# Attention block with split-precision matmuls: probabilities scored two units ahead instead of one

## The diff under test

Scores run two units ahead of the attended unit (`AHEAD = 2`) and not one, on every engine, and the squares in DRAM have four slots and not two. SyncE saves unit n+2 after the loads of unit n. The projections of a head come one segment earlier, so the order of the results, of the weight loads, of the statistics and of the next image's normalisation is shifted with them. In a segment, ScalarE rounds the first loaded pair before exponentials 2 and 3 of the unit ahead, GpSimd subtracts for that pair between scalings 1 and 2, and VectorE finishes one ring result after each of the first three transposes.

```diff
@@ -38,26 +38,27 @@
 
 
 NEXT = HEADS
+AHEAD = 2
 FIRST_RESULTS = [("mean", 0, 0), ("variance", 0, 0), ("k", 0, 0), ("k", 0, 1), ("q", 0, 0),
-                 ("vt", 0, 0), ("vt", 0, 1), ("q", 0, 1), ("tv", 0, 0), ("tv", 0, 1)]
+                 ("vt", 0, 0), ("vt", 0, 1), ("q", 0, 1), ("k", 1, 0), ("k", 1, 1), ("q", 1, 0),
+                 ("tv", 0, 0), ("tv", 0, 1)]
 
 
 def segment(s, last):
-    h = s // 2
-    if last and s >= 6:
-        return {6: [("tv", 3, 0), ("tv", 3, 1)], 7: [("project", 0, m) for m in range(CC)],
-                8: [("project", 1, m) for m in range(CC)]}[s]
-    keys = [("k", h + 1, 0), ("k", h + 1, 1), ("q", h + 1, 0)]
-    turned = [("tv", h, 0), ("tv", h, 1)]
-    if s == 0:
-        return keys
-    if s == 8:
+
+    turned = [("tv", s // 2, 0), ("tv", s // 2, 1)] if s % 2 == 0 and s > 0 and not (last and s == UNITS) else []
+    if s == UNITS:
         return turned + [("project", 1, m) for m in range(CC)]
-    if s % 2 == 0:
-        return turned + ([("variance", 0, 0)] if s == 4 and not last else []) + keys
-    mean = [("mean", 0, 0)] if s == 3 and not last else []
-    queries = [("vt", h + 1, 0), ("vt", h + 1, 1), ("q", h + 1, 1)]
-    return mean + queries + ([("project", 0, m) for m in range(CC)] if s == 7 else [])
+    h = (s + 3) // 2
+    if last and h >= HEADS:
+        keys = []
+    elif s % 2:
+        keys = [("k", h, 0), ("k", h, 1), ("q", h, 0)]
+    else:
+        keys = [("q", h, 1), ("vt", h, 0), ("vt", h, 1)]
+    before = [("mean", 0, 0)] if s == 3 and not last else []
+    after = [("variance", 0, 0)] if s == 3 and not last else []
+    return turned + before + keys + after + ([("project", 0, m) for m in range(CC)] if s == 7 else [])
 
 
 def in_order(last):
@@ -290,7 +291,7 @@
             def save_blocks(n):
                 for a in range(GROUPS):
                     sp.dma_start(
-                        squares[n % 2, :, a, :].rearrange("(g j) n -> j g n", g=GROUPS),
+                        squares[n % 4, :, a, :].rearrange("(g j) n -> j g n", g=GROUPS),
                         blocks[a * SQ:(a + 1) * SQ, :, :, :].rearrange("p g c n -> p g (c n)"),
                     ).then_inc(blocks_saved[n % 2], DMA_DONE)
 
@@ -298,7 +299,7 @@
                 tiles = slice(i * TILES, (i + 1) * TILES)
                 sp.dma_start(
                     turned[:, :, tiles, :].rearrange("p a c n -> p a (c n)").bitcast(F32),
-                    squares[n % 2, :, :, i * HALF:(i + 1) * HALF],
+                    squares[n % 4, :, :, i * HALF:(i + 1) * HALF],
                 ).then_inc(turned_landed[i][n % 2], DMA_DONE)
 
             sp.wait_ge(blocks_ready, TILES)
@@ -306,6 +307,9 @@
             sp.wait_ge(blocks_saved[0], SAVED)
             load_turned(0, 0)
             load_turned(1, 0)
+            for n in (1, 2):
+                sp.wait_ge(blocks_ready, TILES * (n + 1))
+                save_blocks(n)
             sp.wait_ge(w_saved, 4 * DMA_DONE)
             sp.wait_ge(w_loaded[0], DMA_DONE)
             sp.wait_ge(w_loaded[1], DMA_DONE)
@@ -337,23 +341,22 @@
                     if n == UNITS:
                         for m in range(CC):
                             store(m, 0)
+                        for m in range(CC):
+                            load_rows(m, 0)
                     if n < UNITS or not last:
-                        sp.wait_ge(blocks_ready, TILES * UNITS * b + TILES * (n + 1))
-                        save_blocks(n)
                         sp.wait_ge(blocks_saved[n % 2], saved_by(b, n))
                         sp.sem_inc(sp_turn, 1)
                         sp.wait_ge(attend_done, PAIRS * (UNITS * b + n - 1) + 2)
                         load_turned(0, n)
-                    if n == UNITS:
-                        for m in range(CC):
-                            load_rows(m, 0)
-                    if n < UNITS or not last:
                         sp.wait_ge(attend_done, PAIRS * (UNITS * b + n))
                         load_turned(1, n)
-                    if n == 2:
-                        load_weights(3, place.count(("q", 1, 1)))
-                    if n in (4, 6) and not last:
-                        load_weights(n // 2 + 2, place.count(("q", n // 2, 1)))
+                    if n == 1:
+                        load_weights(3, place.count(("vt", 1, 1)))
+                    if n in (3, 5) and not last:
+                        load_weights((n + 5) // 2, place.count(("vt", (n + 1) // 2, 1)))
+                    if n + AHEAD < UNITS or not last:
+                        sp.wait_ge(blocks_ready, TILES * UNITS * b + TILES * (n + AHEAD + 1))
+                        save_blocks(n + AHEAD)
                 for m in range(CC):
                     store(m, 1)
                 if not last:
...
             def batch(b, last):
                 for s in range(1, UNITS + 1):
-                    here, ahead = UNITS * b + s, UNITS * b + s + 1
-                    scored = s < UNITS - 1 or not last
+                    here, ahead = UNITS * b + s, UNITS * b + s + AHEAD
+                    scored = s + AHEAD < UNITS or not last
                     attends = s < UNITS or not last
                     if scored:
-                        for t in range(TILES):
-                            scale(ahead, t)
+                        scale(ahead, 0)
+                        scale(ahead, 1)
                     if attends:
                         low_part(here, 0)
+                    if scored:
+                        scale(ahead, 2)
+                        scale(ahead, 3)
+                    if attends:
                         low_part(here, 1)
-                    if s == 5 and not last:
+                    if s == 4 and not last:
                         normalise(2)
                     if attends:
                         low_part(here, 2)
                         low_part(here, 3)
-                    if s == 4 and not last:
+                    if s == 3 and not last:
                         gains(b + 1)
                         normalise(0)
                         normalise(1)
-                    if s == 5 and not last:
+                    if s == 4 and not last:
                         normalise(3)
 
             with pool.Fori(0, BATCHES - 1) as b:
...
                 for s in range(1, UNITS + 1):
-                    ahead = UNITS * b + s + 1
-                    scored = s < UNITS - 1 or not last
+                    ahead = UNITS * b + s + AHEAD
+                    scored = s + AHEAD < UNITS or not last
                     attends = s < UNITS or not last
                     split = [r for r in segment(s, last) if two_parts(r)]
                     if scored:
                         exponential(ahead, 0)
                         exponential(ahead, 1)
                     o_part(b, s - 1)
-                    if s % 2 == 0 and split:
+                    while split and split[0][0] == "tv":
                         high(place, split.pop(0))
-                        high(place, split.pop(0))
+                    if attends:
+                        high_part(b, s, 0)
                     if scored:
                         exponential(ahead, 2)
                         exponential(ahead, 3)
                     if attends:
-                        high_part(b, s, 0)
                         high_part(b, s, 1)
-                    if len(split) > 1:
+                    if split:
                         high(place, split.pop(0))
                     if attends:
                         high_part(b, s, 2)
-                    if len(split) > 1:
+                    if split:
                         high(place, split.pop(0))
                     if attends:
                         high_part(b, s, 3)
                     for result in split:
                         high(place, result)
-                    if s == 5 and not last:
-                        act.wait_ge(ring_ready, place.count(("q", 3, 1)))
+                    if s == 4 and not last:
+                        act.wait_ge(ring_ready, place.count(("vt", 3, 1)))
                         for c in range(CC):
                             y_part(b + 1, c)
 
...
+                    def finish_next():
+                        result = results.pop(0)
+                        if result[0] == "mean":
+                            whole_mean(b + 1, place)
+                        elif result[0] == "variance":
+                            whole_variance(b + 1, place)
+                        else:
+                            finish(place, result, b)
+
                     if scored:
                         maximum(ahead, 0)
                         maximum(ahead, 1)
@@ -706,38 +725,29 @@
                         inverse(ahead, 1)
                     o_part(b, s - 1)
                     while results and results[0][0] == "tv":
-                        finish(place, results.pop(0))
+                        finish_next()
                     if scored:
```

(112 more changed lines are left out.)

## The computation

```python
mean = jnp.mean(x, axis=(1, 2, 3), keepdims=True)
var = jnp.var(x, axis=(1, 2, 3), keepdims=True)
y = (x - mean) / jnp.sqrt(var + EPS)
y = y * gn_weight[None, :, None, None] + gn_bias[None, :, None, None]
y = y.reshape(b, c, s).transpose(0, 2, 1)            # b=16, c=512, s=1024
q, k, v = jnp.split(y @ qkv_w.T + qkv_b, 3, axis=-1)  # then 4 heads of 128
attn = jax.nn.softmax(jnp.einsum('bhqd,bhkd->bhqk', q, k) * scale, axis=-1)
o = jnp.einsum('bhqk,bhkd->bhqd', attn, v)
o = o.transpose(0, 2, 1, 3).reshape(b, s, c) @ out_w.T + out_b
return x + o.transpose(0, 2, 1).reshape(b, c, h, w)
```

## Baseline

| what | value |
|---|---|
| median of 3 runs | 3380.39 us (3376.43 to 3386.6) |
| the profiled execution, its own time | 3382.85 us |
| span of the profile | 3381.1 us, 40014 instructions |
| TensorE (PE) busy | 3016.6 us, 89%, 12864 matmuls |
| VectorE (DVE), GpSimd (POOL), ScalarE (ACT) busy | 2055.0, 1929.4, 1490.3 us |
| mean granted TensorE clock | 0.953 |
| DMA | 748.57 MB, mean 221 GB/s, 72.2% of 16 engines' span |

### Profiler output for the unedited kernel

The page is one execution under the profiler, slowest core; times in us unless marked ns, Lnnn a source line. Parts: engine busy times, 40 slices in busy tenths (PEclk is TensorE's granted clock), DMA queues, the critical chain, the costliest instruction groups (busy, mean ns, idle before and its releaser), DMA issues.

```text
span 3381.1 us, 40014 instructions
## 1 busy us (share of the span) xinstructions
PE 3016.6 (89%) x12864; PEld 2438.1 (72%) x12864; DVE 2055.0 (61%) x2581; ACT 1490.3 (44%) x2126; POOL 1929.4 (57%) x1130
## 2 busy tenths in 40 slices
PE   6988898898998888988889888998899989899997
PEld 4777677776777767776777767777777777777775
DVE  5665656656566564656656656566565656656563
ACT  4544434445354353444535445353453534534453
POOL 4664656556465474655646556465564655647464
PEclk9999999999999999999999999999999999999999
DMA  7767777676776777767777676776767767677676
GB/s 275 226 187 249 220 218 229 187 250 212 238 221 189 253 207 239 220 187 253 207 240 223 192 243 200 243 229 190 243 206 241 223 192 242 207 251 218 203 215 183
DMA packets 265852, 748.57 MB, mean 221 GB/s; under 512 B 18720, under 2 KB 18720, under 8 KB 257312
## 3 DMA queue, kind: packets, MB, share of 16 engines
q1 hardware_dynamic: 265488, 745.61, 72.2%
q10 hardware_dynamic: 144, 0.01, 0.0%
HBM read 437.27 MB, written 308.28 MB: 221 GB/s over the span
## 4 chain that ended last, share of the span: by engine, by line
PE 38%; DMA 21%; issue 11%; DVE 10%; POOL 10%; ACT 5%; SPq 4%; DVEq 0%; POOLq 0%; ACTq 0%
PE ring L757 17%; DMA squares_dram<-blocks 12%; PE attended L757 11%; PE bank L757 10%; POOL turned L402 7%; DMA turned<-squares_dram 6%; DVE blocks L613 4%; SPq L292 4%; DMA rows<-x_dram 3%; ACT turned_hi L490 3%; DVE neg_max L605 2%; POOL x_in L391 2%; DVE rows L639 1%; ACT probs L484 1%; DVE v_lo L628 1%
## 5 line engine op out<-in xcount | busy, mean ns | idle before, releaser
L402 POOL TENSOR_TENSOR turned<-turned,turned_hi 128x1024 fp32r<-128x1024 f32 x512 | 1239.4, 2452 | 424.0 <-ACT turned_hi L490 423.9
L396 POOL TENSOR_SCALAR probs<-probs,row_scale 128x1024 f32<-128x1024 f32 x512 | 577.0, 1128 | 988.3 <-DVE row_scale L609 983.1
L757 PE MATMUL ring<-y_hi,w_now 128*128 128x512 f32 x3072 | 984.7, 395 | 44.1 <-DVEq L642 27.2
L484 ACT ACTIVATE probs<-bank,neg_max 128x1024 f32<-128x1024 f32 x512 | 572.2, 1118 | 1023.0 <-DVE neg_max L605 1022.7
L605 DVE TENSOR_REDUCE neg_max<-bank 128x1 f32<-128x1024 f32 x512 | 619.4, 1221 | 273.1 <-PE bank L757 252.2
L490 ACT ACTIVATE turned_hi<-turned 128x1024 fp32r<-128x1024 f32 x512 | 518.5, 1052 | 534.4 <-DMA turned<-squares_dram 534.2
L757 PEld LDWEIGHTS ring<-y_hi,w_now 128*128 128x128 f32 x3072 | 584.9, 190 | 174.0 <-issue 49.7
L613 DVE STREAM_TRANSPOSE blocks<-probs 128x1024 f32<-128x1024 f32 x512 | 618.6, 1228 | 38.7 <-DMA squares_dram<-blocks 28.0
L757 PE MATMUL attended<-turned_hi,v_hi 128*128 128x512 f32 x1024 | 437.0, 427 | 217.7 <-POOL turned L402 216.0
L757 PE MATMUL ring<-y_lo,w_now 128*128 128x512 f32 x1536 | 604.5, 394 | 0.0
L757 PE MATMUL bank<-k_hi,q_hi 128*128 128x512 f32 x1024 | 421.3, 411 | 71.2 <-ACT probs L484 66.7
(11 more groups left out here) (57 smaller groups left out, 2770.1 us busy)
## 6 DMA issues: line engine op xcount, KB each, us to landing
squares_dram<-blocks SPq DMA_DIRECT2D x512, 512.0 KB, 8.1
turned<-squares_dram SPq DMA_DIRECT2D x256, 1024.0 KB, 5.6
w_now<-w_split_dram SPq DMA_DIRECT2D x62, 1536.0 KB, 9.5
x_in<-x_dram SPq DMA_DIRECT2D x64, 512.0 KB, 10.7
rows<-x_dram SPq DMA_DIRECT2D x128, 256.0 KB, 5.5
out_dram<-rows SPq DMA_DIRECT2D x128, 256.0 KB, 2.1
w_split_dram<-w_now SPq DMA_DIRECT2D x2, 1536.0 KB, 9.1
blocks<-w_qkv_dram SPq DMA_DIRECT2D x2, 768.0 KB, 8.2
```

Source lines behind the costliest of these rows:

```text
L396: pool.tensor_scalar(probs[:, t, :], probs[:, t, :], row_scale[:, t:t + 1], 1.0, ALU.mult, ALU.mult).then_inc(probs_ready, 1)
L402: pool.tensor_tensor(turned[:, :, pair, :], turned[:, :, pair, :].bitcast(F32), turned_hi[:, :, pair, :].bitcast(F32), ALU.subtract).then_ ...
L484: act.activation(probs[:, t, :], scores_of(t), ACT.Exp, bias=neg_max[:, t:t + 1], accum_out=row_sum[:, t:t + 1]).then_inc(exp_ready, 1)
L757: done = nc.tensor.matmul(psum, left, right, start=(m == 0), stop=(m == final))
```

## On the chip

The kernel now needs 13.4% more time.

The change makes the kernel slower: 3833.82 us (median of 3 runs, 3832.28 to 3835.73) against 3380.39 us, a ratio of 1.1339 with a 95% interval of 1.131 to 1.1368. The prediction was 3152 us, in a range of 3040 to 3310 us, so the direction is wrong. The first fence is the page of the kernel after: span, and TensorE's busy time.

A forecast was written before the change was run, and what follows sets the result against it. The prediction took TensorE, busy 89% of the span, as the bound. From 3380 us, -160 (attend wait), -33 (exponential wait), -50 (clock) and +15 (drain) gave 3152 us, range 3040 to 3310 us.

The forecast's parts named there:

- the load no longer waits for its own save: At SyncE's load of turned squares: scoring two units ahead has the load's save issued a unit earlier.
- the attend wait: TensorE's 216.0 us wait for the low half of the turned squares: three quarters were to go, -160 us.
- strongest way to the other side: SyncE's in-order loads behind the next unit's last transpose: 1 us more than 26.4 us per unit gives about 3500 us; slower 0.09.
- The 6.4 of 11.2 us that were to leave the chain: From the first save's issue to the load's, 11.2 us: only the next save's 4.79 us issue was to stay.
- two give-backs: Last transpose after three ring results and a GpSimd subtraction; saves and loads overlapping on the DMA engines; neither given a size.
- The clock term: TensorE's matmuls: fewer gaps raise the clock, 2907 us against 3017 busy, half the difference counted as -50 us.
- Half of the exponential wait: TensorE's 66.7 us of score tiles waiting for exponentials: half was to go, -33 us.
- The +15 us for a longer drain: A longer drain was to give back about +15 us.

## Looking back

### Why the prediction was wrong

**The main cause.** The changed order makes a ring in which each load of turned squares waits on the load of the unit before, through ScalarE, VectorE and SyncE and without TensorE: ScalarE rounds the first loaded pair ahead of exponentials 2 and 3; VectorE's four transposes stand behind those exponentials and between projection results that ScalarE rounds after further loaded pairs; SyncE issues the save of those transposes ahead of the next unit's load. One turn took 25.9 us (5.0 us of issue, 10.6 us to land, 10.3 us to the last transpose). The loads of an image's six inner units follow each other by 25.5 to 29.2 us (medians by place in the image), while TensorE has 85 matmuls in that turn, 19 us of work at the 0.226 us each that they took before where TensorE never stopped. The ring was cut in two places that share no edit. With the next save issued behind the load, on SyncE alone, the kernel took 3256.87 us. With SyncE left alone, but exponentials 2 and 3 ahead of the rounding and the transposes ahead of the projection results, it took 3198.85 us, and five of these six intervals fell to 19.8 to 21.3 us; the sixth stayed at 29.0. The change as made took 3833.82 us. Of the 40 us per image that this open order takes off the intervals between loads, 31 are inside the image, where the turn above lies, and 9 at its boundary.

**What each part does.** Scoring two units ahead with four slots and all that came with it, in an order that leaves the ring open, is worth 5.8% (3198.85 against 3395.67 us of the kernel before beside it, one time each). The placing costs about 635 us (3833.82 less 3198.85), and either half of it alone still costs more than half of that: with the exponentials and scalings ahead of the rounding and the subtraction, but the transposes left between the projection results, the kernel took 3543.16 us; with only the transposes together, 3610.53 us.

**The step that failed: "the load no longer waits for its own save", so most of the attend wait goes.** The attend wait is TensorE's wait for the low half of the turned squares; three quarters of its 216.0 us, -160 us, were to go, and it grew to 289.1 us. The load's own save is off the path, as said. But the load got another thing to wait for, the last transpose for the next unit, and that one hangs on the previous load. The prediction named such a ring as its strongest way to the other side, at about 3500 us, and gave 9% to a slower kernel. It closed the ring through GpSimd's subtraction; the chain of waits of the turn goes through ScalarE instead, which rounds the loaded pair ahead of two exponentials and then rounds the projection results that the transposes stand between. With the ring opened on ScalarE, GpSimd and VectorE the attend wait did fall to 41.8 us, so the term had about the right size for a kernel without the ring. Two sizes made the ring look harmless:

- *The 6.4 of 11.2 us that were to leave the chain.* Only 1.2 us left it. Before, the load was issued 11.2 us after the save began and landed in 5.6 us, 16.8 in all. After, it was issued after 5.0 us and landed in 10.6, 15.6 in all; it now travels beside the save. The pages of before and after, median us to landing last:

```profile
squares_dram<-blocks SPq DMA_DIRECT2D x512, 512.0 KB, 8.1
turned<-squares_dram SPq DMA_DIRECT2D x256, 1024.0 KB, 5.6
```

```profile
squares_dram<-blocks SPq DMA_DIRECT2D x512, 512.0 KB, 6.2
turned<-squares_dram SPq DMA_DIRECT2D x256, 1024.0 KB, 10.6
```

   These medians are over both loads of a unit; the first alone, which the ring hangs on, took 5.5 us before and 10.3 after. The Trainium skill's page DMA: Bandwidth & Descriptors (section "Queues, rings and completion order") says that each DMA engine takes its descriptors in ring order, which agrees with a load that waits out the bytes of the save issued just ahead of it; that it queues behind them, and does not share the engines with them, no run here separates. The prediction listed two give-backs and put no number on either: the last transpose behind three projection results, which is a link of the ring, and the overlap of saves and loads. The overlap is no loss by itself: made to wait until the save had landed, the first load took 5.6 us (median) and the kernel 3965.64 us.

- *The ring against the average unit.* The 3500 us came from a ring 1 us longer than 26.4 us, the mean of all units. But units differ: the ring binds inner ones, whose matmuls needed 19 us in the turn above, and the two intervals at an image's boundary were longer, 36.2 and 38.4 us. A ring of 26 us inside the image is not even with a mean of 26.4 us; with the boundary it gives a mean of 29.6 us (237 us per image).

**The clock term had the wrong sign for the same reason.** It was to give back 50 us as gaps went (half of the 110 us that it names is 55); the gaps grew, the granted clock fell from 0.953 to 0.917, and the same matmuls took 125 us more. Where the ring was open by reordering, they took 2952.3 us at 0.972, 64 us less than before: the term had the right size for a kernel without the ring. The page TensorE: Matmul & The Clock Gate of the Trainium skill (section "HAM oscillation — how this bites in real kernels") describes idle gaps that lower TensorE's clock; the two directions seen here agree with it.

**The two small terms.** Half of the exponential wait (TensorE waiting for a score bank until an exponential has read it), -33 us, was to go; it grew from 66.7 to 99.3 us, and with the ring opened by reordering it was still 85.7 us. So this term failed without the ring too, and why stays open. The +15 us for a longer drain were given without a row, and no run here separates them.

**What stays open.** TensorE's waits of 109.2 us for weights and of 64.0 and 61.6 us around the statistics and k_lo came with the ring and are not among the large waits with the save behind the load; which part of the 635 us each carried was not separated. Nor was the place of ScalarE's rounding separated from that of GpSimd's subtraction, since the two were moved together, and what makes up the 9 us per image at the boundary is not shown. Moving the first half's stores and row loads at the boundary behind the loads gained nothing (3837.58 us); in the one boundary whose chain of waits was read it goes through TensorE's own work. The second half's stores, row loads, weights and input loads stand between a save and a load for 15.7 us in the chain (1977.5 to 1993.2); moving those was not tried.

### What to carry to other kernels

Deeper prefetch moved a wait here, and the place it moved to is read from the program order of every engine that it passes: follow a load forward through each engine's queue until it either ends or comes back to the issue of the next load, and if it comes back, add up that ring and set it beside the bottleneck's work in the same unit, not beside the mean of all units. Two orders opened the ring here: work for the unit ahead in front of what waits for a transfer, on every engine of the ring at once (on some of them alone more than half of the loss stayed), or a load in front of a save that must still be computed. A wait that appears on an engine with time to spare (here VectorE for exponentials, 293 to 1151 us) points at such a ring sooner than the bottleneck's own waits, which were spread over five places. Its absence proves nothing: with only the exponentials moved forward that wait was 281.6 us, while the kernel still took 3543.16 us and VectorE waited for rounded projection results instead.

### What the runs showed of the hardware

The first load of a unit (1 MB) landed in 5.5 to 5.6 us (medians) when the save of 2 MB before it had landed, and in 10.3 us (10.6 in the turn shown) when it was issued right behind that save's last part: in that turn overlapping saved 1.2 us of a chain of 16.8 us, where the issue times alone had promised 6.4.
